# Biases of values and output of a second attention, moved from eight matmuls per sequence to one row that GpSimd adds to x

**Trace summary.** The page is one execution under the profiler, slowest core; times in us unless marked ns, Lnnn a source line. Parts: engine busy times, 40 slices in busy tenths (PEclk is TensorE's granted clock), DMA queues, the critical chain, the costliest instruction groups (busy, mean ns, idle before and its releaser), DMA issues. The chain is left out here.

```text
span 1263.8 us, 47198 instructions
## 1 busy us (share of the span) xinstructions
PE 1091.6 (86%) x19882; PEld 817.1 (65%) x19882; DVE 1036.6 (82%) x1696; ACT 932.9 (74%) x1266; POOL 791.1 (63%) x695
## 2 busy tenths in 40 slices
PE   2249999999999999999999999999767788998888
PEld 1116777777677676776777777767645556666667
DVE  6759898988988989889898898988767477787663
ACT  2229898988989889889898898988734466666543
POOL 3449898887989889888898888988334011111031
PEclk9999999999999999999999999999979899999989
DMA  5011121211111111112121111111000011111001
GB/s 208 0 40 46 40 49 38 51 38 47 40 47 42 46 42 45 44 36 53 36 52 36 42 46 40 49 39 46 7 1 11 16 39 41 28 30 45 8 18 51
DMA packets 38279, 51.57 MB, mean 41 GB/s; under 512 B 12150, under 2 KB 19222, under 8 KB 37816
## 3 DMA queue, kind: packets, MB, share of 16 engines
q1 hardware_dynamic: 34712, 44.37, 13.4%
q10 hardware_dynamic: 3360, 4.20, 1.1%
HBM read 6.58 MB, written 2.10 MB: 7 GB/s over the span
## 5 line engine op out<-in xcount | busy, mean ns | idle before, releaser
L755 DVE TENSOR_TENSOR ah_pt_lo<-ah_turned,ah_pt_hi 128x1024 f16<-128x1024 f32 x256 | 312.3, 1220 | 38.1 <-ACT ah_pt_hi L626 37.7
L748 DVE TENSOR_REDUCE ah_neg_max<-ah_scores 128x2 bf16<-128x1024 f32 x256 | 311.0, 1215 | 0.8 <-PE ah_scores L532 0.7
L619 ACT ACTIVATE ah_turned<-ah_turned 128x1024 f32<-128x1024 f32 x256 | 261.1, 1020 | 26.0 <-PE ah_turned L518 26.0
L626 ACT ACTIVATE ah_pt_hi<-ah_turned 128x1024 f16<-128x1024 f32 x256 | 262.2, 1024 | 8.1
L560 PE MATMUL ah_pv<-ah_v_hi,ah_pt_hi 128*128 128x65 f16 x2048 | 214.4, 195 | 1.8 <-DVE ah_pt_lo L755 0.9
L561 PE MATMUL ah_pv<-ah_v_lo,ah_pt_hi 128*128 128x64 f16 x2048 | 212.0, 192 | 0.0
L562 PE MATMUL ah_pv<-ah_v_hi,ah_pt_lo 128*128 128x65 f16 x2048 | 210.9, 193 | 0.0
L560 PEld LDWEIGHTS ah_pv<-ah_v_hi,ah_pt_hi 128*128 128x128 f16 x2048 | 183.8, 97 | 27.0 <-issue 1.2
L439 POOL TENSOR_TENSOR ah_sin_part<-ah_sin_part,aw_sin 128x512 f32<-128x512 f32 x126 | 160.2, 1271 | 63.9 <-DMA ah_sin_part<-ah_qk_full 63.2
L710 POOL TENSOR_TENSOR ah_rot_lo<-ah_cos_part,ah_rot_hi 128x512 f16<-128x512 f32 x128 | 148.3, 1168 | 64.7 <-ACT ah_rot_hi L641 64.5
L561 PEld LDWEIGHTS ah_pv<-ah_v_lo,ah_pt_hi 128*128 128x128 f16 x2048 | 187.6, 98 | 0.2
(11 more groups left out here) (236 smaller groups left out, 2521.4 us busy)
## 6 DMA issues: line engine op xcount, KB each, us to landing
ah_sin_part<-ah_qk_full SPq DMA_DIRECT2D x512, 64.0 KB, 2.1
b_k_stack<-b_k_hi SPq DMA_DIRECT2D x64, 32.0 KB, 1.9
b_q_stack<-b_q_hi ACTq DMA_DIRECT2D x64, 32.0 KB, 2.0
out_x<-m_x_all SPq DMA_DIRECT2D x8, 256.0 KB, 2.0
m_x_all<-in_x ACTq DMA_DIRECT2D x1, 1792.0 KB, 8.6
p_w_raw<-in_w_a SPq DMA_DIRECT2D x1, 1536.0 KB, 11.1
b_k_stack<-b_k_lo SPq DMA_DIRECT2D x32, 32.0 KB, 2.0
b_q_stack<-b_q_lo SPq DMA_DIRECT2D x32, 32.0 KB, 2.0
```

The costliest lines, as they stand in the source:

```text
L619: act.activation(turned[:, u % 2, :, :, :], turned[:, u % 2, :, :, :], ACT.Exp).then_inc(exp_ready, 1)
L626: act.activation(pt_hi[:, u, :, :, :], turned[:, u % 2, :, :, :], ACT.Copy).then_inc(pt_hi_ready, 1)
L748: dve.tensor_reduce(neg_max[:, u, :], scores[:], AX.X, ALU.max, negate=True).then_inc(max_ready, 1)
L755: dve.tensor_tensor(pt_lo[:, u, :, :, :], turned[:, u % 2, :, :, :], pt_hi[:, u, :, :, :], ALU.subtract).then_inc(pt_split, 1)
```

**Old kernel.**

| what | before |
|---|---|
| time, median of 3 runs | 1265.76 us (1263.82 to 1267.87) |
| profiled execution: its own time, and its span | 1265.98 us, 1263.8 us |
| TensorE matmul busy | 1091.6 us (86%) |
| VectorE busy | 1036.6 us (82%) |
| ScalarE busy | 932.9 us (74%) |
| GpSimd busy | 791.1 us (63%) |
| granted TensorE clock, mean | 0.986 of full speed |

**Reference program.**

```python
def _chunked_attention(x, wq, bq, wk, bk, wv, bv, wo, bo):
    B, S, E = x.shape
    H, T = (NUM_HEADS, CHUNK_SIZE)        # 16, 128
    D = E // H
    C = S // T
    def proj(w, b):
        y = jnp.einsum('bse,fe->bsf', x, w) + b
        return y.reshape(B, C, T, H, D).transpose(0, 3, 1, 2, 4)
    q, k, v = proj(wq, bq), proj(wk, bk), proj(wv, bv)
    a_intra = softmax(einsum('bhctd,bhcsd->bhcts', q, k) * scale)
    intra = einsum('bhcts,bhcsd->bhctd', a_intra, v)
    k_means, v_means = k.mean(axis=3), v.mean(axis=3)
    s_inter = einsum('bhctd,bhjd->bhctj', q, k_means) * scale      # then causal over chunks
    inter = einsum('bhctj,bhjd->bhctd', softmax(s_inter), v_means)
    out = (intra + inter).transpose(0, 2, 3, 1, 4).reshape(B, S, E)
    return einsum('bse,fe->bsf', out, wo) + bo
...
x = x + attention_b(layernorm(x))
x = x + ffn(layernorm(x))
```

**Modification.** The rows of bv and bo leave `bias_rows`, and with them the bias matmul in each chunk of `project_v` and `project_out`. Once, during the first feed forward, VectorE splits 2 bv, TensorE multiplies it by wo (`value_bias`), and VectorE adds bo (`value_rows`); the result is the same row in all 128 partitions. For every sequence GpSimd adds that row to x in place (`add_rows`), after the norm has read x and before VectorE adds the attention's output (`add_out`). Two small DMAs bring bv and bo.

```diff
-        bias_raw = s.sb("bias_raw", [2, 4, DIM], F32)
-        bias_hi = s.sb("bias_hi", [2, 4, DIM], F16)
+        bias_raw = s.sb("bias_raw", [2, 2, DIM], F32)
+        bias_hi = s.sb("bias_hi", [2, 2, DIM], F16)
...
+        bv_out = small[:, 256:256 + DIM]
...
             def project_v(n):
...
                 for c in range(CHUNKS):
-                    pe.matmul(side[:, chunk(c)], one_rows[:, 0:P], w["bias_rows"][:, 2, :], start=True, stop=False)
                     mm = three_products(pe, side[:, chunk(c)], xt_hi[:, chunk(c)], xt_lo[:, chunk(c)], w["v_hi"][:],
-                                        w["v_lo"][:], first=False)
+                                        w["v_lo"][:])
                 mm.then_inc(v_ready, 1)
+
+            def value_bias():
+                pe.wait_ge(bv_split, 2)
+                three_products(pe, bv_out, bv_hi[:].to_broadcast([P, P]), bv_lo[:].to_broadcast([P, P]), w["o_hi"][:],
+                               w["o_lo"][:]).then_inc(bv_summed, 1)
 
             def value_means(n):
                 pe.wait_ge(v_copied, n + 1)
+                if is_first(n):
+                    pe.wait_ge(rows_ready, 1)
...
                 for c in range(CHUNKS):
                     to = side[:, chunk(c)]
-                    pe.matmul(to, one_rows[:, 0:P], w["bias_rows"][:, 3, :], start=True, stop=False)
                     three_products(pe, to, at_hi[:, par, chunk(c)], at_lo[:, par, chunk(c)], vmo_hi[:, par, :],
-                                   vmo_lo[:, par, :], first=False, last=False)
+                                   vmo_lo[:, par, :], last=False)
                     mm = three_products(pe, to, ot_hi[:, chunk(c)], ot_lo[:, chunk(c)], w["o_hi"][:], w["o_lo"][:],
                                         first=False)
...
                     if n == 4:
                         project_q(0)
+                        value_bias()
...
+            sp.dma_start(bv_raw[:], d["bv_b"]).then_inc(bv_in, 16)
+            sp.dma_start(bo_rows[:], d["bo_b"]).then_inc(bv_in, 16)
...
+            def add_rows(n):
+                pool.wait_ge(rows_ready, 1)
+                pool.wait_ge(normed_ready, TPB * n + TPB)
+                x4 = x_block(n)
+                pool.tensor_tensor(x4, x4, added_rows[:].unsqueeze(1).to_broadcast([P, TPB, DIM]),
+                                   ALU.add).then_inc(x_biased, 1)
...
                     value_columns(n, 1 - par)
                     value_means(n)
                     inter_normalise(n)
+                add_rows(b)
...
+            def split_value_bias():
+                dve.wait_ge(bv_in, 32)
+                dve.tensor_scalar(bv_hi[:], bv_raw[:], 2.0, None, ALU.mult).then_inc(bv_split, 1)
+                dve.wait_ge(bv_split, 1)
+                dve.scalar_tensor_tensor(out=bv_lo[:], in0=bv_raw[:], scalar=2.0, in1=bv_hi[:], op0=ALU.mult,
+                                         op1=ALU.subtract).then_inc(bv_split, 1)
+
+            def value_rows():
+                dve.wait_ge(bv_summed, 1)
+                dve.scalar_tensor_tensor(out=added_rows[:], in0=bv_out, scalar=1.0 / WSCALE, in1=bo_rows[:], op0=ALU.mult,
+                                         op1=ALU.add).then_inc(rows_ready, 1)
...
             def add_out(p):
                 dve.wait_ge(op_ready, p + 1)
+                dve.wait_ge(x_biased, p + 1)
...
                     if n == 3:
                         key_lo(0)
                         key_means(0)
+                        split_value_bias()
...
                     if n == 4:
                         query_lo(0)
+                        value_rows()
                         dve.memset(v_cols[:], 0.0).then_inc(columns_zero, 1)
...
-        wb["bias_rows"] = s.sb("bias_rows", [P, 4, DIM], F16)
+        wb["bias_rows"] = s.sb("bias_rows", [P, 2, DIM], F16)
...
+    d["bv_b"] = f["attn_b_bv"][:, None]
+    d["bo_b"] = np.broadcast_to(f["attn_b_bo"], (P, DIM))
```

More of the change, by code:

```diff
@@ L926, in dve_step, with after_first_attention @@
         self.dve_sum(dve, n)
-def after_first_attention(nc, x_all, ident, minus_half, w, wf, out):
+def after_first_attention(nc, d, x_all, ident, minus_half, w, wf, out):
     SEQS = BATCH
@@ L987, in after_first_attention @@
         v_scale = s.sb("v_scale", [P, 1], F32)
+        bv_raw = s.sb("bv_raw", [P, 1], F32)
+        bv_hi = s.sb("bv_hi", [P, 1], F16)
+        bv_lo = s.sb("bv_lo", [P, 1], F16)
+        bo_rows = s.sb("bo_rows", [P, DIM], F32)
+        added_rows = s.sb("added_rows", [P, DIM], F32)
         inter = s.sb("inter", [P, CHUNKS * INTER], F32)
@@ L1010, in after_first_attention @@
         vm_out = small[0:INTER, 128:128 + DIM]
+        bv_out = small[:, 256:256 + DIM]
+        bv_in = s.sem("bv_in")
+        bv_split = s.sem("bv_split")
+        bv_summed = s.sem("bv_summed")
+        rows_ready = s.sem("rows_ready")
+        x_biased = s.sem("x_biased")
         tables_set = s.sem("tables_set")
@@ L1802, in program @@
             attention_a(nc, x_all, ident, wa)
-        after_first_attention(nc, x_all, ident, minus_half, wb, wf, out)
+        after_first_attention(nc, d, x_all, ident, minus_half, wb, wf, out)
 def layouts(a):
@@ L1838, in layouts @@
         d[f"w{name}_b"] = f[f"attn_b_w{name}"].T
-    d["bias_b"] = np.broadcast_to(np.stack([f[f"attn_b_b{name}"] for name in "qkvo"]), (2, 4, DIM))
+    d["bias_b"] = np.broadcast_to(np.stack([f[f"attn_b_b{name}"] for name in "qk"]), (2, 2, DIM))
+    d["bv_b"] = f["attn_b_bv"][:, None]
+    d["bo_b"] = np.broadcast_to(f["attn_b_bo"], (P, DIM))
     d["second_row"] = np.array([[0.0], [-1.0]], dtype=np.float32)
```

**Estimate beforehand.** The prediction took TensorE to set the pace in units 4 and 6 of a second-attention step. Removed matmuls (-3.3 us) and added work (+0.3 us) summed to -3.0 us, giving 1262.7 us, range 1260.0 to 1265.6.

**Outcome.** About level: a run takes 0.29% less time than it did.

| what | before | after |
|---|---|---|
| time, median of 13 runs each | 1264.79 us (1263.31 to 1267.87) | 1260.70 us (1259.55 to 1264.36) |
| ratio, 95% interval | | 0.9971 [0.9963, 0.9980] |
| profiled execution: its time, and its span | 1265.98 us, 1263.8 us | 1263.88 us, 1262.1 us |

A forecast was written before the change was run, and what follows sets the result against it.

The forecast's parts named there:

- the price by the distance between starts: In project_v and project_out, each bias matmul costs its place in TensorE's row, 0.056 us, not its 219 ns or so.
- its place on the path: Units 4 and 6 of a second-attention step: the chain that ended last runs on TensorE through all of project_v and project_out.
- The additions on GpSimd are free here: Per sequence, one GpSimd addition of 1.27 us behind the inter-chunk weights, 10.2 us of work in all, off the path.
- The feared slowdown of 0.8 us per step: GpSimd's additions slow VectorE or ScalarE, or delay GpSimd's next chain-bound operation, in eight steps: 1269 us; chance of slower 0.04.
- fifteen projections counted: Seven project_v and eight project_out on the path, four matmuls removed from each, 0.22 us each time: 3.3 us.
- 0.3 us for the work added to the first feed forward: Three matmuls and three VectorE operations, once in the first feed forward: 0 to 0.6 us estimated on the path.
- the forecast's 3.0 us (3.3 less 0.3): Whole kernel: -3.3 us for removed matmuls, +0.3 us for added work, sum -3.0 us, 0.24%.

**Why the prediction was right.**

The prediction gave 1262.7 us (1260.0 to 1265.6) and a gain of 3.0 us, 0.24%, with no change over 0.3% as the likeliest outcome. Measured were 1260.7 us and a ratio of 0.9971 [0.9963, 0.9980], a gain of 3.7 us. One us of the 2.0 us between 1262.7 and 1260.7 is the kernel before itself, whose median was 1265.76 us over 3 runs and 1264.79 us over 13. The interval of the gain, 0.20 to 0.37%, has the 0.3% inside it: on which side the point fell was luck.

**The main cause: 56 bias matmuls left TensorE's row in the second attention, where TensorE is on the path, at 0.056 us each, 3.1 us.** A regular step of that attention (one of its eight sequences) fell from 24.49 to 24.04 us, half of it behind the value projection and half behind the output projection. With the matmuls put back on rows of zeros, and all else of the change kept, the step was 24.48 us and the time 1.0003 of the kernel before [0.9993, 1.0013]. Four of them per chunk in either projection made the step 24.92 or 24.93 us. So the price by the distance between starts, not by the 219 ns of a matmul, was right, and so was its place on the path.

What the Trainium skill says agrees: "TensorE: Matmul & The Clock Gate", section "Wait — 56ns, not 53.3ns?", gives 55 to 56 ns between starts of 128-column matmuls at the full clock. The trace has 0.056 us at a granted clock of 1.00, each with a weight load of its own. The same page of the Trainium skill, section "Back-to-back issue gap", gives some 81 ns for such pairs with weight loads. The trace does not show that; the measured 0.056 us decides.

**The additions on GpSimd are free here**, as forecast. They take 1.275 us each, 10.2 us in all, and with three of them per sequence instead of one the step stayed at 24.04 us and the time at 1260.57 us. The feared slowdown of 0.8 us per step did not come: VectorE's row maximum took 1.22 us with one or with three additions. But this hangs on what VectorE does meanwhile, which the forecast named as its rival and did not look up. In the second attention every VectorE instruction beside an addition reads PSUM, with one addition per sequence and with three. In the feed forwards, where GpSimd adds in the same form, VectorE is held. Timeline of the kernel before:

```profile
1199.38 0.17 DVE L102 TENSOR_TENSOR f_mean<-f_stats 128x4 f32<-128x4 f32 x1
...
1202.68 1.27 POOL L887 TENSOR_TENSOR m_x_all<-m_x_all,m_b 128x512 f32<-128x512 f32 x1 [1.23 <-DVE f_normed L124]
...
1203.41 0.55 DVE L102 TENSOR_TENSOR f_mean<-f_stats 128x4 f32<-128x4 f32 x1
```

Of the 16 executions of this instruction, whose two inputs both lie in SBUF, the 12 beside such an addition took 0.55 to 0.56 us and ended within 0.03 us of the addition's end; the other 4 took 0.17 us. The Trainium skill, "GPSIMD Engine Reference", section "Key points", names contention with VectorE instructions that take two inputs from SBUF; the trace agrees with it by these 0.38 us, and the row maximum, which reads PSUM, shows none.

**Mis-sized, small: fifteen projections counted, fourteen on the path.** The prediction let all eight output projections count. The last stands in the second feed forward, where its matmuls ran until 1212.5 us while the chain was with ScalarE. Group of the output projection's 32 bias matmuls, and the chain of the kernel before:

```profile
L1241 PE MATMUL b_side<-m_bias_rows,b_one_rows x32: 219/219/230, 1050.2 to 1212.5; 128*128 128x128 f16 x32
```

```profile
1211.05 1.28 ACT L872
1212.35 5.47 ACT f_hidden L872 x8
1217.81 0.50 ACT f_xt_hi L135
```

This stretch of ScalarE took 6.76 us with four bias matmuls beside it, 6.77 us with none and 6.76 us with sixteen. The other seven output projections gave back 0.22 to 0.23 us each, and so did the value projections in the regular steps; the value projection of the first step gave back 0.15 us.

**Without a counterpart: 0.3 us for the work added to the first feed forward.** From the same VectorE instruction there to the first row maximum it took 62.98 us before and 63.11 and 63.01 us in two executions of the changed kernel, but 63.46 us with the matmuls taken out and nothing added: no cost can be told from the scatter. So the forecast's 3.0 us (3.3 less 0.3) came close to the 3.1 us of the main cause because two small errors cancelled.

**Not foreseen: some 0.6 us in single steps, and 0.35 us outside the span.** The third step of the kernel before took 25.08 us, 0.59 us over its regular 24.49. There ScalarE's queue spent 2.18 us on issuing two query DMAs, ahead of a copy for which TensorE then waited 1.15 us; in the changed kernel the same two took 1.24 us, the wait was 0.22 us and the step 24.05 us. Timelines of before and after:

```profile
1063.88 2.18 ACTq L1360 DMA_DIRECT2D b_q_stack<-b_q_hi  x2
...
1066.15 0.60 ACT L1392 ACTIVATE b_heads_t<-fb_banks 128x512 f32<-128x512 f32 x1 [2.31 <-PE fb_banks L1173]
...
1066.89 0.65 PE L1209 MATMUL fb_banks<-b_probs_t,b_v_cols 128*32 128x128 f32 x16 [1.15 <-ACT b_heads_t L1392]
```

```profile
1064.53 1.24 ACTq L1377 DMA_DIRECT2D b_q_stack<-b_q_hi  x2
...
1065.87 0.60 ACT L1409 ACTIVATE b_heads_t<-fb_banks 128x512 f32<-128x512 f32 x1 [1.37 <-PE fb_banks L1190]
...
1066.61 0.64 PE L1226 MATMUL fb_banks<-b_probs_t,b_v_cols 128*32 128x128 f32 x16 [0.22 <-ACT b_heads_t L1409]
```

The third step was long in the three kernels whose output projection has the bias matmuls (25.08, 25.18 and 25.65 us, 0.6 to 0.7 over their regular step) and regular in the five traces without them (24.03 to 24.05 us, and 24.93 us with four matmuls in the value projection). But in two of those five, one of them the first trace of the changed kernel, the sixth step had such a stretch instead (24.55 and 24.64 us). In all five long steps one DMA issue of 1.58 to 1.79 us stands ahead of that copy; an issue as long elsewhere (1.78 us, in the second trace of the changed kernel) cost its step nothing. These are single executions: that the removal itself shortens the third step is not shown. The time also exceeds the span by 2.2 us before and by 1.8 us in every kernel that has the whole change or the change with matmuls added, but by 2.15 us where the matmuls alone were taken out. So 0.35 us came with something else in the change; with what was not tried.

The traces then bound the gain on both sides of the measured 3.7 us. From its first row maximum to its last the second attention took 189.50 us before, and 186.81 and 186.21 us in two executions of the changed kernel: 2.7 us less with the long sixth step and 3.3 us less without it. With the last output projection (0.22 us, behind that maximum) and the 0.35 us outside the span this makes 3.3 and 3.9 us. The forecast had the main term right, and lacked these two small ones.

**What to carry to other kernels.**

Price a short matmul in a row by the distance between starts on the chain of waits, times the places where the chain runs through it, and leave out those that stand beside the chain. An engine that idles 20 of 24 us in a step, as GpSimd does here, takes an elementwise addition for nothing if its result is needed late and if no instruction that it holds up runs beside it: look up the neighbours in the trace, as the feed forwards of this kernel show. For differences under half a per cent, read the repeated step in the trace: a regular one repeats to 0.03 us where whole executions scatter by 4 to 6 us, and an irregular one stands out.

**What the runs showed of the hardware.**

Two executions of the same changed kernel had spans of 1262.1 and 1257.9 us, and 3.6 of these 4.2 us lay ahead of the second attention: its first row maximum came at 1005.37 and 1001.73 us. The stretches from 900 to 920 and from 920 to 940 us in the two traces (busy us of PE, PEld, DVE, ACT, POOL, then granted clock, DMA share, GB/s):

```profile
900.00:920.00 20.00, 15.85 (x287) 13.61 (x284) 10.41 (x14) 9.55 (x11) 0.00 (x0) 0.85 0.01 2
920.00:940.00 20.00, 10.22 (x37) 5.18 (x37) 13.12 (x59) 6.20 (x9) 7.88 (x7) 0.67 0.02 3
```

```profile
900.00:920.00 20.00, 14.51 (x294) 12.29 (x288) 11.09 (x16) 9.21 (x11) 0.00 (x0) 1.00 0.01 2
920.00:940.00 20.00, 11.58 (x51) 6.67 (x52) 13.40 (x62) 8.42 (x12) 7.86 (x7) 0.74 0.01 3
```

Here the first attention ends and the first feed forward starts; TensorE is busy for 10 to 12 us of the second 20 us, and the granted clock falls from its level of 2.4 GHz to 1.2 GHz for part of the stretch: earlier in the slower execution (0.85 on average before 920 us) than in the other (1.00). From 908 to 914 us TensorE was busy for 3.6 of 6 us in both; then the clock stood at 1.2 GHz from 914 to 920 us in the slower execution and at 2.4 GHz in the other. The mean granted clock of an execution, between 0.981 and 0.988 over all of these, goes with its time: the kernel before had a median span of 1261.3 us at 0.988 and of 1265.2 us at 0.984. That is the likely reason why the matmuls' removal alone looked smaller by its median than by its steps.

ScalarE's queue took between 0.48 and 1.67 us to issue one DMA of the same form in the trace of before, and where a long issue stood ahead of a copy that TensorE needed it reached the path. What makes an issue long is open.

GpSimd can hold VectorE for longer than an addition: beside GpSimd's one memset of 3.51 us a VectorE instruction on 128x4 elements took 2.70 us in the traces of before and after and ended with it; the other seven times it took 0.17 us.
